# Combine stage of an attention and soft-mixture layer: two more chunks weighed in rounded parts, the last queries weighed in parts in another bank, and two moves in the order of the last steps

### What does this kernel compute?

```python
logits = (einsum('tzd,ed->tze', xn, phi_w) + phi_b).reshape(t, z, 64, 32)
C = softmax(logits, axis=2)               # over the 64 experts
...
Y = einsum('tznp,npH->tzH', C, Y_tilde)   # combine
x = x + Y
```

### What was edited?

- Chunks 14 and 15 are weighed in rounded parts as well, in steps 2 to 6 and 8. Their parts lie in `more_h` and `more_l`, which are the places of the first 1024 tokens in `xT2h` and `xT2l`. ScalarE writes `more_h` after the exponential of chunk 13, VectorE writes `more_l` between `rest(3)` and `gather(3)`. `yt_h` and `yt_l` hold eight chunks instead of six.
- Step 8 weighs chunks 8 to 15 in parts too. Its sum goes to the first logits bank, and the transposes of block 6's result come after its first group of four chunks.
- In step 7 `scale(2)` comes before the residual instead of after it. `sums` of the last block stays behind two groups.

```diff
-        yt_h, yt_l = (sb(f"yt_{n}", [128, TO - FROM, D], F32R) for n in ("h", "l"))
+        yt_h, yt_l = (sb(f"yt_{n}", [128, NCH - FROM, D], F32R) for n in ("h", "l"))
+        more_h, more_l = (v[:, 0:2 * CHUNK].rearrange("p (c s) -> p c s", c=2)
+                          for v in (xT2h, xT2l))
         def split(q):
-            return 1 <= q < STEPS - 1
+            return 1 <= q < STEPS - 1 or q == STEPS
+        def whole(q):
+            return split(q) and q >= 2
+        def splits(q):
+            return q - 1 if q < STEPS else STEPS - 2
+        def ysum(n):
+            return lg[:, 0, :] if n == STEPS else yps[:, :]
+        AT = 1
...  # scalar
+                    def rounded_more():
+                        act.wait_ge(lg_done, NCH)
+                        act.activation(more_h[:, :, :], e[1 - par][3][:, 2:4, :],
+                                       ACT.Copy).then_inc(more_hi, 1)
                             if split(q) and c in (11, 12):
                                 rounded(c - 9)
+                            if whole(q) and c == 13:
+                                rounded_more()
+                    elif split(q):
+                        rounded(2)
+                        rounded(3)
+                        rounded_more()
...  # vector
+                    def rest_more():
+                        dve.wait_ge(more_hi, splits(q))
+                        dve.tensor_tensor(more_l[:, :, :], e[1 - par][3][:, 2:4, :],
+                                          more_h[:, :, :].bitcast(F32),
+                                          ALU.subtract).then_inc(more_rest, 1)
+                    if use and not split(q):
+                        scale(2)
                     if end:
...
-                    if use and not split(q):
-                        scale(2)
+                    if q == STEPS:
+                        rest(2)
                     if use:
                         scale(3)
-                    if split(q):
+                    if split(q) and make:
                         rest(2)
                     if make and not last:
                         gather(2)
                     if split(q):
                         rest(3)
+                    if whole(q):
+                        rest_more()
...  # tensor, weigh
-                            two = FROM + place_of(j).stop
+                            two = first + 4 if whole(q) else FROM + place_of(j).stop
                             for c in range(first, two):
                                 d = c - FROM
...
+                                if c == TO:
+                                    pe.wait_ge(more_rest, splits(q))
+                                w_h = hi[:, d, :] if c < TO else more_h[:, c - TO, :]
+                                w_l = lo[:, d, :] if c < TO else more_l[:, c - TO, :]
+                                pe.matmul(ysum(q), yt_h[:, d, :], w_h, start=False, stop=False)
+                                pe.matmul(ysum(q), yt_h[:, d, :], w_l, start=False, stop=False)
+                                ins = pe.matmul(ysum(q), yt_l[:, d, :], w_h,
+                                                start=False, stop=stop)
-                        if j == 0:
+                        if j == 0 and q < STEPS:
                             wait(pe, yT_ready, q - 1)
...  # tensor, step
-                    if end:
+                    def turn():
...
+                    if end and q != STEPS:
+                        turn()
                     for j in range(4):
                         if use:
                             weigh(j)
+                        if q == STEPS and j == 0:
+                            turn()
-                        if last and j == 1:
+                        if last and j == AT:
                             sums(q)
```

More of the change, by code:

```diff
@@ L1445, in combine @@
                                                       sem("c_hi"), sem("c_rest"))
+        more_hi, more_rest = sem("c_more_hi"), sem("c_more_rest")
         def split(q):
-            return 1 <= q < STEPS - 1
+            return 1 <= q < STEPS - 1 or q == STEPS
[5 more added lines that the diff above has]
+            return lg[:, 0, :] if n == STEPS else yps[:, :]
         def place(q, j):
@@ L1479, in step @@
                         wait(act, t_ps, q - 2)
-                        act.activation(yT[:, :], yps[:, :], ACT.Copy).then_inc(yT_ready, 1)
+                        act.activation(yT[:, :], ysum(q - 1), ACT.Copy).then_inc(yT_ready, 1)
                     def rounded(j):
@@ L1494, in step @@
                                 rounded(c - 9)
-                act.activation(yt_h[:, :, :], yt[:, FROM:TO, :], ACT.Copy).then_inc(yth_ready, 1)
+                            if whole(q) and c == 13:
[4 more added lines that the diff above has]
+                        rounded_more()
+                act.activation(yt_h[:, :, :], yt[:, FROM:NCH, :], ACT.Copy).then_inc(yth_ready, 1)
                 steps(step)
@@ L1528, in rest @@
                     def rest(j):
-                        dve.wait_ge(hi_ready, 2 * (q - 1) + j - 1)
+                        dve.wait_ge(hi_ready, 2 * splits(q) + j - 1)
                         dve.tensor_tensor(lo[:, place_of(j), :], e[1 - par][j][:, divided(j), :],
@@ L1569, in _ @@
                 dve.wait_ge(yth_ready, 1)
-                dve.tensor_tensor(yt_l[:, :, :], yt[:, FROM:TO, :], yt_h[:, :, :].bitcast(F32),
+                dve.tensor_tensor(yt_l[:, :, :], yt[:, FROM:NCH, :], yt_h[:, :, :].bitcast(F32),
                                   ALU.subtract).then_inc(ytl_ready, 1)
@@ L1600, in weigh @@
                         if split(q) and j >= 2:
-                            pe.wait_ge(rest_ready, 2 * (q - 1) + j - 1)
+                            pe.wait_ge(rest_ready, 2 * splits(q) + j - 1)
                             if q == 1:
                                 pe.wait_ge(ytl_ready, 1)
-                            two = FROM + place_of(j).stop
+                            two = first + 4 if whole(q) else FROM + place_of(j).stop
                             for c in range(first, two):
                                 d = c - FROM
[L1607 to L1612, removed]
+                                if c == TO:
+                                    pe.wait_ge(more_rest, splits(q))
+                                stop = c == NCH - 1
+                                w_h = hi[:, d, :] if c < TO else more_h[:, c - TO, :]
[4 more added lines that the diff above has]
+                                                start=False, stop=stop)
                         else:
                             pe.wait_ge(scaled, 4 * (q - 1) + place(q, j))
-                        if j == 0:
+                        if j == 0 and q < STEPS:
                             wait(pe, yT_ready, q - 1)
                         for c in range(two, first + 4):
-                            ins = pe.matmul(yps[:, :], yt[:, c, :], e[1 - par][j][:, c % 4, :],
+                            ins = pe.matmul(ysum(q), yt[:, c, :], e[1 - par][j][:, c % 4, :],
                                             start=(c == 0), stop=(c == NCH - 1))
```

### What did one profiled run look like?

How to read it: one execution, slowest core, us unless ns; L and a number is a source line. 1 busy time by engine, 2 the same in 40 slices (tenths; PEclk the granted TensorE clock), 3 DMA queues, 4 the chain that set the end, 5 groups by cost and what they waited for, 6 DMA issues and landing times. The chain is left out here.

```text
span 905.8 us, 17379 instructions
## 1 busy us (share of the span) xinstructions
PE 848.2 (94%) x6404; PEld 616.5 (68%) x6404; DVE 761.3 (84%) x1068; ACT 440.3 (49%) x891; POOL 416.0 (46%) x409
## 2 busy tenths in 40 slices
PE   3888999999999999979999999999999999999987
PEld 3766888888888887556666666666566676667743
DVE  7566888888888888449999999999868888898884
ACT  3445666666666666453333333333464444453410
POOL 4757777788788888334555555555400000000000
PEclk9988999999999999999999999999999999999999
DMA  6456544554554555300350000000000000000000
GB/s 170 136 150 183 154 146 150 155 150 146 151 151 147 152 156 160 112 20 1 106 132 1 0 1 1 1 0 1 1 2 0 12 1 12 12 12 0 12 12 24
DMA packets 50990, 66.46 MB, mean 73 GB/s; under 512 B 6745, under 2 KB 39865, under 8 KB 50777
## 3 DMA queue, kind: packets, MB, share of 16 engines
q1 hardware_dynamic: 50010, 65.08, 24.6%
q10 hardware_dynamic: 896, 0.26, 0.2%
HBM read 42.12 MB, written 23.07 MB: 72 GB/s over the span
## 5 line engine op out<-in xcount | busy, mean ns | idle before, releaser
L485 POOL TENSOR_TENSOR e<-e,rden_d 128x1024 f32<-128x1024 f32 x64 | 122.6, 1915 | 119.3 <-DVE rden_d L842 119.3
L624 ACT ACTIVATE pt<-score 128x768 f32<-128x768 f32 x128 | 103.5, 809 | 97.5 <-PE score L1173 87.2
L907 DVE TENSOR_REDUCE mx<-score 128x6 f16<-128x768 f32 x128 | 122.5, 957 | 21.9 <-PE score L1189 21.8
L1118 PE MATMUL sums<-e,xn 128*128 128x512 f32 x256 | 121.1, 594 | 1.1 <-DVE raw L878 0.8
L502 POOL TENSOR_SCALAR_AFFINE_SELECT pt<-pt 128x512 f32<-128x512 f32 x128 | 80.8, 637 | 74.9 <-ACT pt L624 74.9
L924 DVE TENSOR_TENSOR prod<-sums,rope 128x512 f32<-128x512 f32 x128 | 87.8, 686 | 31.2 <-PE sums L1158 30.3
L607 ACT ACTIVATE e<-score 128x1024 f32<-128x1024 f32 x64 | 65.5, 1023 | 98.7 <-PE score L1103 98.7
L1185 PE MATMUL score<-mask,identb 128*128 128x256 bf16 x256 | 72.1, 282 | 14.4 <-DVE mx L907 8.3
L847 DVE TENSOR_REDUCE md<-score 128x32 f32<-128x1024 f32 x64 | 78.3, 1223 | 4.8 <-PE score L1094 4.5
L511 POOL TENSOR_TENSOR rot<-prod 128x512 f32<-128x512 f32 x64 | 81.6, 1275 | 1.2 <-DVE prod L924 1.2
L1189 PE MATMUL score<-ks,qs 120*128 120x128 f16 x768 | 80.3, 221 | 0.0
(11 more groups left out here) (228 smaller groups left out, 2052.2 us busy)
## 6 DMA issues: line engine op xcount, KB each, us to landing
ks<-rope_d SPq DMA_DIRECT2D x96, 128.0 KB
qs<-rope_d SPq DMA_DIRECT2D x96, 128.0 KB
rope_d<-rh SPq DMA_DIRECT2D x64, 128.0 KB
rope_d<-rl SPq DMA_DIRECT2D x64, 128.0 KB
ks<-content_d SPq DMA_DIRECT2D x96, 32.0 KB
qs<-content_d SPq DMA_DIRECT2D x96, 32.0 KB
content_d<-ch SPq DMA_DIRECT2D x16, 128.0 KB, 3.4
content_d<-cl SPq DMA_DIRECT2D x16, 128.0 KB, 5.0
```

The source lines that it names most:

```text
L485: pool.tensor_tensor(w, w, rden_d[:, u % 2, :].unsqueeze(2) .broadcast_to([128, HALF_E, SLOTS]), ALU.mult).then_inc(scaled, 1)
L624: act.activation(pt[:, (u // 2) % 2, at:at + 2, :], score[:, 0:2, 0:384], ACT.Exp, scale=SCALE).then_inc(exp_done, 1)
L907: dve.tensor_reduce(mx[:, half, :, at:at + 3:2].rearrange("p b e -> p e b"), score[:, 2:4, 0:384].rearrange("p e (b t) -> p e b t", b=3), ...
L1118: ins = pe.matmul(sums[:, 512 * j:512 * j + 512], xn2[:, v, 0:D], e[:, (u - 3) % 4, 512 * j:512 * j + 512], start=(v == 0), stop=(v == TIL ...
```

### What were the times without the change?

| what | value |
|---|---|
| time, median of 3 runs (lowest to highest) | 909.77 us (909.43 to 911.34) |
| the profiled execution: its time, its span | 907.59 us, 905.8 us |
| busy in the span: PE (TensorE), DVE (VectorE), ACT (ScalarE), POOL (GpSimd) | 94%, 84%, 49%, 46% |
| mean granted TensorE clock | 0.986 |
| last part of the span, us 710 to 906: waits of PE in total | 4.1 us (2.7 for `sums`, 2 x 0.7 for `yT`) |
| one pass of DVE over four chunks (L1510, L1524, L1530), one half of it (L1530) | 2.29 us, 1.22 us |
| reciprocal of the denominators on DVE (L1537) | 3.36 us |
| residual on DVE (L1548), last sum on DVE (L1519), copy of y on ACT (L1480) | 0.69 us, 0.69 us, 0.60 us |

### What did the forecast say?

TensorE was taken to bound the combine, with VectorE setting the end in step 8. About 1.7 us from steps 2 to 6 and 4.2 from the tail gave 5.9 us less: 904.0 us, range 902.3 to 906.5.

### What happened to the run time?

The kernel needs nearly the same time, 0.48% less.

| | before | after |
|---|---|---|
| median (lowest to highest), 20 runs of each | 909.13 us (905.87 to 912.21) | 903.78 us (900.39 to 910.40) |
| ratio of after to before, 95% interval | | 0.9952 (0.9935 to 0.9968), or 2.9 to 5.9 us less |
| profiled execution: time, span | 907.59, 905.8 us | 903.59, 901.9 us |
| `yt_h` made, just ahead of step 1 (start on ScalarE) | us 676.84 | us 678.86 |
| y of step 1 copied, to y of step 6 copied (steps 2 to 6) | 705.58 to 850.67: 145.09 us | 707.57 to 850.91: 143.34 us |

The account below looks back on a forecast made before the run.

Parts of the forecast that it names:

- The pace behind the wait: Step 7: the matmuls behind TensorE's wait, which ran slowly after it, should also keep their pace; no separate size given.
- the feared way to the slower side: Steps 2 to 6: copy and remainder, 2.3 us in series, fall into each step's loop; 917 us; chance of slower 0.03.
- the 1.2 us gap at the transposes: Step 8: weighing group 0 ahead of the transposes removes their 1.2 us gap.
- VectorE's chain: Tail: scale(3) of step 7 through rest(3) of step 8, then 12 products of 2.8 us, ending about 896.8, not 901.

### Why was the prediction right?

The forecast was 904.0 us, faster; the measured median is 903.78. The forecast gain was 5.9 us, 1.7 from steps 2 to 6 and 4.2 from the last two steps. ScalarE copies each step's product y out of its bank; from the copy of step 1 to that of step 8, the stretch by which the kernels are compared here, the combine took 195.57 us before and 189.63 after, so 5.94 less: 1.75 in steps 2 to 6 and 4.19 in the last two. Whole runs gave a ratio of 0.9952 (0.9935 to 0.9968), 2.9 to 5.9 us, so the forecast gain lies at the edge of that interval. That the medians meet the forecast within 0.22 us is partly luck, as the times of one kernel spread over 6 to 10 us; it is the steps that bear the forecast out. What whole runs show less than the stretch is not settled: the first copy of y lay between us 705.58 and 709.66 over six profiles whose code ahead of the combine was the same. In two of the six TensorE was slow at the start of step 1, for 1.55 us (last section); for the rest no run here tells spread from a small cost.

**The main cause** is the earlier `scale(2)` in step 7. VectorE stood 2.41 us there waiting for transposes, with that work at hand; filling the wait brought the last sums forward. With this move alone in the kernel before, the stretch fell by 4.01 us, to 191.56, of which 3.90 in step 7 (35.40 to 31.50 us); with it alone taken back from the changed kernel, step 7 was at 35.40 again. The gain has two terms, both forecast:

- *The wait.* TensorE's wait for the last sums was to fall from 2.70 us to under half a microsecond beyond the normal hand-over. It fell to 0.49 us, and the sums came 2.20 us earlier counted from the end of step 6 (25.68 to 23.48).
- *The pace behind the wait.* Before, the weight loads of the matmuls started 0.85 us apart up to 3.5 us behind the wait, then 0.43; the granted clock over the 9.72 us from the sums to the copy of y was 0.82, a mix of the 1.2 and the 2.4 GHz level. After, it was 1.00 and 8.03 us. That is 1.69 us. It was told from other causes by filling the wait of the kernel before with three full-precision products that nobody reads (one profile): the sums came at the same time, the clock stayed at 1.00, and the stretch behind them took 8.03 us. The Trainium skill (TensorE: Matmul & The Clock Gate, Part 1, "What's actually happening") says that the clock has a full and a half rate, set by how busy the engine has been; the factor of two in these starts and the filled wait agree.

**Chunks 14 and 15 in parts.** Forecast 0.35 us a step over five steps, with ScalarE's copy and VectorE's remainder hidden. Steps 2 to 6 took 143.34 us instead of 145.09. VectorE's wait ahead of the next gather shrank from 2.27 to 1.17 us and did not vanish, and ScalarE's wait for the logits of chunk 14 from 2.69 to 1.78 us, so the feared way to the slower side, copy and remainder inside the loop, did not come about. Two kernels that differ in this part alone, both with the earlier `scale(2)` and the old step 8, took 144.98 and 143.20 us in steps 2 to 6. A full-precision product of a chunk takes 0.87 us and one of its three rounded products 0.23, a factor of 3.8. The Trainium skill (FP8 and Floating Point Precision, "TensorE Precision Notes") says that a true 32-bit product is four passes through the array, two halves against two; the factor agrees, and three rounded products are what is left when the smallest of the four is dropped.

**Step 8.** The forecast said that the 1.2 us gap at the transposes goes and that VectorE then sets the end. The second is in the trace: TensorE waits 0.27 and 0.89 us for VectorE. The first holds in part: the first four chunks start at once, but of the gap only the pause of 0.69 us is gone, and the transposes still run, now behind those chunks. So the step took 14.78 us instead of 15.08. With step 8's full-precision chunks, bank and order of transposes as before in the changed kernel, it took 15.08 us again: of some 2.1 us that TensorE was spared (8 chunks at 0.18, and the pause) 0.3 reached the end. The size of the gap did not matter to the forecast, as its end was set by VectorE's chain, followed instruction by instruction instead of adding the savings up. It put the last product at us 896.8; the copy behind that product came at 897.20, and 0.24 us of the difference is that step 6 ended later than in the kernel before, so the chain was placed within 0.2 us.

**What was expected wrongly on the way.** With `scale(2)` alone put back in the changed kernel I expected VectorE's chain to hide half of the loss of 3.89 us in step 8. It hid 0.34 us: the residual in that chain waits for transposes that queue behind the slow matmuls, and VectorE stood 1.26 us there.

### What carries over to other kernels?

When an engine waits in program order for one input while later work of its own is ready, move that work ahead if it fits into the wait, as 2.29 us of work did here in 2.41. It is worth the wait of whoever depends on it and, if that is TensorE, it can be worth slow matmuls behind the pause too, here 1.7 us on top of 2.2. Near the end of a kernel follow the chain across the engines instead of adding up what one of them saves: 2.1 us less for TensorE in the last step were worth 0.3. Where runs spread by several microseconds ahead of the change, compare the stretch between two fixed instructions in the profiles.

### What was not expected of the hardware?

Three products whose results nobody reads, in a wait of 2.70 us, shortened step 7 by 1.69 us (35.40 to 33.71) though the work that was waited for came no sooner. In the last two steps a pause of 0.69 us ahead of the transposes left the matmuls behind it at 0.43 us apart, and so did the pause of 0.49 us ahead of the sums in the kernel after; in step 8 of the changed kernel with `scale(2)` put back, a pause of 1.34 us left the granted clock at 1.00.

The length of the pause alone does not tell what follows. At the start of the combine TensorE stands still for 1.69 us in all six profiles, at the same place in the code. In four of them the clock stayed at 1.00 behind it. In the other two, the kernel before with only `scale(2)` moved and the changed kernel with it put back, it was 0.69 over the matmuls behind the pause, and these took 5.5 instead of 4.0 us. The stretch from the first matmul behind that pause to the second logits matmul behind the sums of step 1, in the kernel before and in that with only `scale(2)` moved (length, busy time of the engines, clock, DMA):

```profile
676.86:680.83 3.97, 3.97 (x16) 2.91 (x16) 1.00 (x2) 2.62 (x4) 0.00 (x0) 1.00 0.03 6
```

```profile
675.83:681.35 5.52, 5.52 (x15) 4.04 (x16) 0.99 (x2) 2.62 (x4) 0.00 (x0) 0.69 0.01 4
```

What decided between the two, no run here shows. So the 1.69 us of slow matmuls in step 7 are what the two profiles with the long wait show, and not a charge known for every execution.
